# All periods written out with constant waits, and no small GpSimd operation behind a wait

### What does this kernel compute?

```python
# block 0: binary convolutions of three shifted copies, batch norm, residual, PReLU
out = sign(x + bias0)
s = conv3x3(out, bw(w0)) + conv3x3(shift4(out, 1), bw(w1)) + conv3x3(shift4(out, 3), bw(w2))
# bw(w): mean(|w|) per output channel * sign(w)
out = bn(s) + x + bias1
z = where(out > 0, out, prelu_a * out) + bias2
# block 1: Haar transform, fusion, two attentions, projection, inverse Haar
wav = concat(haar_dwt(z))                      # 4 x 64 channels, 28 x 28
fused = relu(bn1(conv1x1(wav, fusion_w)))
sp = sigmoid(conv7x7(concat(mean_c(fused), max_c(fused)))) * fused
ch = sigmoid(mlp(mean_hw(sp)) + mlp(max_hw(sp)))
projected = relu(bn2(conv1x1(ch * sp, proj_w)))
return haar_idwt(projected) + z
```

### Which lines change?

The loop over periods 5 to 14 becomes plain repetition in the program text, so that all 19 periods are written out and every wait compares with a constant. The helper that put a one-element addition behind each register wait on GpSimd is gone, and with it the buffer `held` and its clearing.

```diff
-        held = sb("held", [1, STEPS + 5])
...
-            for p in range(5):
-                period(p, p % 2)
-            with eng.Fori(5, PAIRS - 2, 2) as p:
-                period(p, 1)
-                period(p + 1, 0)
-            for p in range(PAIRS - 1, PAIRS + 3):
+            for p in range(PAIRS + 3):
                 period(p, p % 2)
...
-            nc.gpsimd.memset(held[0:1, 0:1], 0.0).then_inc(s_zero, 1)
-            pool.wait_ge(s_zero, 13)
-
-            def hold(semaphore, value, k):
-
-                pool.wait_ge(semaphore, value)
-                if not isinstance(value, int):
-                    nc.gpsimd.tensor_tensor(held[0:1, 1 + k:2 + k], held[0:1, 0:1], held[0:1, 0:1], ALU.add)
+            pool.wait_ge(s_zero, 12)
...
-                            hold(s_accB, VAR * (p - 1) + (1, VAR)[v], STEPS + v)
-                            hold(s_cor, STEPS * (p - 1) + (TILES, STEPS)[v], STEPS + 2 + v)
-                        hold(s_t, STEPS * p + n + 1, n)
+                            pool.wait_ge(s_accB, VAR * (p - 1) + (1, VAR)[v])
+                            pool.wait_ge(s_cor, STEPS * (p - 1) + (TILES, STEPS)[v])
+                        pool.wait_ge(s_t, STEPS * p + n + 1)
```

### What does the profiler show before the change?

How to read it: one execution, slowest core, us unless ns; L and a number is a source line. 1 busy time by engine, 2 the same in 40 slices (tenths; PEclk the granted TensorE clock), 3 DMA queues, 4 the chain that set the end, 5 groups by cost and what they waited for, 6 DMA issues and landing times. The chain is left out here.

```text
span 664.9 us, 12644 instructions
## 1 busy us (share of the span) xinstructions
PE 554.3 (83%) x4168; PEld 305.6 (46%) x4168; DVE 555.2 (84%) x604; ACT 435.2 (65%) x678; POOL 352.7 (53%) x431
## 2 busy tenths in 40 slices
PE   0379798899989898999999899898989889896860
PEld 0234455445545544555445544554545545454430
DVE  2457679987789989898998989899799997999585
ACT  5336677785758678585858768587568757675650
POOL 3123234545527658485757759487346756455141
PEclk9989999897879899797979989799789989898976
DMA  8987665776748677776858676786767776651134
GB/s 226 182 140 118 142 121 121 122 191 115 195 94 179 158 130 182 120 201 115 184 125 162 168 132 168 119 214 109 160 149 147 184 119 172 116 136 48 50 79 115
DMA packets 82567, 94.91 MB, mean 143 GB/s; under 512 B 66435, under 2 KB 66823, under 8 KB 82537
## 3 DMA queue, kind: packets, MB, share of 16 engines
q1 hardware_dynamic: 82536, 94.53, 67.7%
HBM read 27.98 MB, written 25.69 MB: 81 GB/s over the span
## 5 line engine op out<-in xcount | busy, mean ns | idle before, releaser
L847 PE MATMUL cv<-planes,wl 128*64 128x392 f16 x2304 | 239.8, 353 | 38.9 <-DMA planes<-pk 20.3
L408 POOL TENSOR_SCALAR qb<-tq 128x392 f16<-128x392 f32 x192 | 144.2, 752 | 134.7 <-ACT tq L509 134.4
L847 PEld LDWEIGHTS cv<-planes,wl 128*64 128x64 f16 x2304 | 125.3, 114 | 150.3 <-issue 72.1
L690 DVE SCALAR_TENSOR_TENSOR xin<-cv,scale,xin 128x392 f32<-128x392 f32 x192 | 117.4, 620 | 65.5 <-PE cv L855 65.0
L509 ACT ACTIVATE tq<-cv,rnd 128x392 f32<-128x392 f32 x192 | 109.7, 582 | 69.8 <-PE cv L847 69.8
L396 POOL TENSOR_TENSOR half<-band 128x784 f32<-128x784 f32 x62 | 138.3, 2248 | 30.4 <-ACT band L446 30.1
L388 POOL TENSOR_TENSOR held<-held 1x1 f32<-1x1 f32 x160 | 70.5, 448 | 133.7 <-ACT tq L509 132.8
L910 PE MATMUL lb<-spa,wp 128*128 128x392 f32 x256 | 113.0, 541 | 2.5 <-ACT spa L537 1.4
L699 DVE SCALAR_TENSOR_TENSOR xin<-qb,scale,xin 128x1568 f32<-128x1568 f16 x48 | 106.9, 2226 | 5.8 <-POOL qb L408 5.5
L446 ACT ACTIVATE band<-lb,bias,inv 128x392 f32<-128x392 f32 x128 | 84.6, 674 | 24.3 <-PE lb L910 24.0
L871 PE MATMUL lb<-zed,wf 128*128 128x392 f32 x240 | 96.3, 545 | 0.0
(11 more groups left out here) (88 smaller groups left out, 430.4 us busy)
## 6 DMA issues: line engine op xcount, KB each, us to landing
xin<-in_x SPq DMA_DIRECT2D x64, 392.0 KB, 5.7
out<-res SPq DMA_DIRECT2D x64, 392.0 KB, 4.8
planes<-pk SPq DMA_DIRECT2D x64, 210.0 KB, 3.6
planes<-planes SPq DMA_DIRECT2D x32, 420.0 KB, 4.8
planes<-wrap SPq DMA_DIRECT2D x128, 49.0 KB, 3.8
planes<-planes SPq DMA_DIRECT2D x32, 103.1 KB, 3.0
planes<-planes SPq DMA_DIRECT2D x32, 99.4 KB, 4.1
zed<-in_wnat SPq DMA_DIRECT2D x1, 864.0 KB, 9.8
```

What stands on the lines that cost most here:

```text
L408: nc.gpsimd.tensor_scalar(qb[:, n, :], tq[:, n % 3, :], -ROUND, 1.0, ALU.add, ALU.mult) \
L690: nc.vector.scalar_tensor_tensor(out=tile_rows(xin, pp, 0, t), in0=cv[:, n % RING, 0:TN], scalar=scale[:, v:v + 1], in1=tile_rows(xin, pp, ...
L847: one = nc.tensor.matmul(cv[f * C:(f + 1) * C, bank, 0:TN].rearrange("p (r w) -> p r w", w=W), wl[:, v, k, :], pl[:, row:row + TR, col:col ...
```

### What were the times without the change?

| | before |
|---|---|
| time, median of 3 runs | 674.01 us (673.61 to 674.03) |
| time of the run that the profile belongs to / its span | not listed apart / 664.9 us |
| TensorE matmul busy | 554.3 us (83%), 4168 instructions |
| VectorE busy | 555.2 us (84%), 604 instructions |
| ScalarE busy | 435.2 us (65%), 678 instructions |
| GpSimd busy | 352.7 us (53%), 431 instructions |
| of that `held` (L388) | 160 instructions, 70.5 us busy, 448 ns mean |
| of that `qb` (L408) | 192 instructions, 144.2 us busy, 752 ns mean |
| mean granted TensorE clock | 0.913 of full speed |

### What was predicted before the run?

VectorE and TensorE were taken to bound the looped periods by turns, GpSimd not limiting. Saving 0.50 to 0.93 us in ten periods gave 5.0 to 9.3 us, taken as 6.5: 667.5 us, range 658 to 678.

### Faster or slower?

New time over old: 1.037, so slower.

The changed kernel took 693.88 us (median of five runs, 688.95 to 696.67) beside 674.03 us of the kernel before: a ratio of 1.037, 95% interval 1.028 to 1.047. It is slower by about 20 us.

What follows compares the result with a forecast made beforehand.

Steps and rivals of the forecast that it cites:

- The sixteen additions of a period: One-element GpSimd additions removed from each of ten looped periods; their GpSimd time was called off the path.
- The PReLU's 0.50 us over its usual 1.83 us: Step 3 of looped periods: VectorE loses its memory turn to small additions; removal, mostly kept, gains 0.50 us a period.
- Written-out periods are a preview: Two already written-out periods took 36.70 and 40.69 us against 37.63 looped; so writing out alone promises no fixed rhythm.
- The strongest way to the other side: Ten periods alternate like the two written-out ones, mean 38.70 us: 684.7 us; slower by over 0.2% had chance 0.20.
- The rounding would come late because it falls badly against GpSimd's own long additions: Reason given for 684.7 us: without the small operations, GpSimd's rounding falls badly against its long additions.
- Loop branches and register waits cost nothing: In the looped periods, branches show no gap and were given nothing; the waits' register arithmetic goes, with no separate gain.
- The clock drops after the wait: Second reason given for 684.7 us: the clock drops after the wait in the slow periods; no separate size.

### Why was the prediction wrong?

The main cause: the one-element additions that the loop put behind GpSimd's waits had kept VectorE from holding up one of GpSimd's roundings. Without the additions ahead of the roundings of convolution tiles 1 and 2, VectorE's PReLU starts just as tile 1's rounding ends, and tile 2's rounding then waits until the PReLU and the two additions of the inverse transform behind it are past. The two roundings took 4.42 us together (0.51 us each alone), TensorE waited 1.81 us for the second, and ran the fusion behind it in 4.11 us instead of 3.08. This happened in eight of the ten formerly looped periods; they took 40.3 us in the mean beside 37.9 before, and the ten together 398.1 us instead of 378.6. With nothing changed but a wait that puts tile 2's rounding ahead of the PReLU, the written-out kernel took 659.88 us instead of 693.88; with the additions of tiles 1 and 2 alone put back it took 668.33; with the fourteen others put back, 694.66.

Point by point:

- *The sixteen additions of a period are GpSimd time, and "as GpSimd time this is off the path".* This failed. GpSimd is idle half the time, but one of its operations, the rounding of tile 2, lies on TensorE's path: with the looped kernel's order TensorE did not wait for it, held up by one VectorE operation it made TensorE wait 0.19 us, held up by three 1.81 us. The additions ahead of tiles 1 and 2 kept the third case out of all but one of the ten periods.
- *The PReLU's 0.50 us over its usual 1.83 us are a loss to the additions, and taking it away brings 5.0 to 9.3 us.* This is the step that turned the sign. The time did go away: the median PReLU took 1.840 us after and 2.092 before. But it had not been a loss. In those 0.50 us VectorE stood still while GpSimd ended the rounding that TensorE wanted next. When the PReLU was made to wait for that rounding by a semaphore, VectorE stood still 0.53 us in the period shown and the kernel became 34 us faster than without. The PReLU of 1.83 us that served as the usual one (at 163.57 us of the kernel before) was itself one that had gone ahead of tile 2's rounding: the two roundings took 4.42 us there, and TensorE's 1.81 us wait at 167.61 came from it.
- *Written-out periods are a preview, and one of the two had a 1.81 us wait for the rounding.* This was right, and the row was read, but weighed too lightly. The strongest way to the other side (684.7 us) counted such a period as every other one; it was eight of ten, and one with the wait took 40.8 us (384.18 - 343.40), just as the written-out one of 40.69 us had. The forecast range, 658 to 678 us, left even the 684.7 out.
- *The rounding would come late because it falls badly against GpSimd's own long additions.* This was the reason given for that other way, and it failed. In the period that was read those additions were over 0.24 us before the roundings started (162.89 and 163.13 us); what held up the second rounding was VectorE's PReLU and the two additions behind it.
- *Loop branches and register waits cost nothing.* No run speaks against it: written out with all sixteen additions put back, the kernel took 663.76 to 675.68 us beside 671.86 to 676.24 of the loop. The spread is too wide to show a microsecond or two, and the two engines did not take their turns as in the loop.
- *The clock drops after the wait.* It does: the granted clock over the stretch from the channel attention to the next filter was 0.94 after and 1.00 before, and the fusion behind the wait took 1.03 of the 2.93 us lost in that stretch. Where the wait was taken away the fusion took 3.06 us again. But other waits went with the same drop: in two of the ten periods of the kernel before, of 39.5 us each, TensorE waited 2.7 us for VectorE's maxima, and over the stretch behind that the clock was 0.87. And behind the spatial filter the clock was 0.75 in both kernels.

What stays open: why a GpSimd operation that waits gets its turn behind one VectorE operation in some periods and behind three in others. The runs show both, and not what chooses. It is open too why the kernel with the added wait is 14 us faster than the kernel before.

### What carries over to other kernels?

An operation that looks useless, or an engine that is slowed by another for half a microsecond, may be what keeps two engines in the good order at a memory that they share; before taking it away, look at what the waiting side's delay buys and who waits for it next. Before a short duration is taken as the undisturbed one, look at what the other engine did in the same microseconds: it may have paid for it. Where the right order is known, write it down as a wait on a semaphore: one wait on VectorE at the place of the contest was worth 34 us here, and left the written-out kernel 14 us below the looped one. If a trace holds a stretch that already runs the way the change would make all of it run, count its bad periods as likely, not as exceptions.

### What did the runs show of the hardware?

Which of VectorE and GpSimd gets the next turn is not settled by when the PReLU is issued alone. In the kernel before it was issued 0.45 us after tile 1's rounding had started (355.03 and 354.58), with a one-element addition next on GpSimd, and it waited 0.50 us. Without that addition it was issued 0.43 us after in the changed kernel (238.44 and 238.01) and 0.47 us after in the run with the fourteen other additions (329.22 and 328.75), and it did not wait (1.83 us); GpSimd's next rounding lost 3.9 us by that, an estimate from 4.42 - 0.51 and 4.46 - 0.51. With only the additions of tiles 1 and 2 put back, one period had the PReLU issued 0.50 us after (276.15 and 275.65), and it did not wait there either, although an addition had started at 276.13.

A one-element addition on GpSimd, 0.18 us alone, took 1.74 us beside one VectorE operation and 3.67 us beside three, so a small operation waits as long as a large one. And a waiting VectorE operation shows the wait inside its own duration (2.33 us for a PReLU of 1.83, 2.31 for two additions of 1.84), not as idle time, so that it looks like a slow operation.
